# Graph network on one core: two blends moved into DRAM sums, destination statistics spread out, six-row pieces, and a reordered attention loop

## The edit

- Dense rows are laid out so that a partition holds six neighbouring rows of a pair in one piece of 2,304 bytes, not two pieces of 1,152.
- In `all1` and `all3` the last sum is no longer made on VectorE: SyncE stores `n` (in `all3`, `n + x`), and GpSimd then issues a DMA that adds `z * (h - n)` to these rows in DRAM.
- Destination rows are gathered bit by bit from the opening pass on, their statistics are taken one tile per unit in `all1`, and the moments of all edges are made at the end of `all1`, one step per unit; `edge1` takes none. All but three units of source statistics lie in the opening pass.
- In attention the query is multiplied by the edge projection in the backward pass; `Z + 1e-6` is made on ScalarE; the sums turned back have a PSUM bank of their own; keys and values are projected two units ahead and scored one ahead; moments are made in two blocks, not in five.

```diff
         def rows(u, w):
-            return table[bass.ds(start, w * U), :].rearrange("(w p j) c -> p w (j c)", p=P, j=J)
+            return table[bass.ds(start, w * U), :].rearrange("(p w j) c -> p w (j c)", w=w, j=J)
...
                 def store(s, i, k):
-                    sp.wait_ge(blended, s.first + u + w)
+                    if not s.adds:
+                        sp.wait_ge(blended, s.first_blend + u + w)
+                    elif s.adds_x:
+                        sp.wait_ge(n_and_x, s.first_x + u + w)
+                    else:
+                        sp.wait_ge(n_ready, s.first + u + w)
...
             @block.gpsimd
+                def add_pair(s, u):
+                    w, k, turn_no = min(2, s.units - u), u % R, u // R
+                    slot = s.pair(k)
+                    pool.wait_ge(stored[slot], s.stores_before[slot] + s.stored_by * (turn_no + 1))
+                    pool.wait_ge(zdiff_done, s.first + u + w)
+                    for dest in s.dests:
+                        pool.dma_start(dest(u, w), pair_of(diff, s, k, w), accum_op=ALU.add).then_inc(added[slot], 16)
...
-                gather(dst_h, x, dst_safe, got_x_dst)
+                for p in range(all1.padded() // 2):
+                    gather_destinations(pool, min(EARLY_DST + 13 * p // 8, E_TILES), min(EARLY_DST + 13 * (p + 1) // 8, E_TILES))
+                    add_pair(all1, 2 * p)
                 all_stored(all2)
                 gather(src_h, h1, src_row, got_h[0])
                 all_stored(all3)
-                gather(src_h, h2, src_row, got_h[1])
+                for p in range(all3.padded() // 2):
+                    gather(src_h, h2, src_row, got_h[1], range(min(7 * p // 4, E_TILES), min(7 * (p + 1) // 4, E_TILES)))
+                    add_pair(all3, 2 * p)
...
                 def take_diff(s, i, k):
+                    if s.adds or s.after is not None and s.after.adds and R * i + k < R:
+                        wait(dve, added[s.pair(k)], s.adds_before[s.pair(k)] + 16 * s.adds * i)
...
                 def finish(s, i, k):
-                    if old is not None:
+                    if old is not None and not old[0].adds:
                         blend(*old)
...
+                        if s is all1 and (not isinstance(i, int) or STATS_TILE0 <= u < STATS_END):
+                            destination_stats(i, k)
                         if s is all1 and isinstance(i, int):
-                            edge_stats_at(u - STATS_FROM)
-                        if s is edge1:
-                            edge_stats_at(u + STATS_AHEAD)
+                            edge_moments_at(u)
...
+                def query_with_edges(n):
+                    mine = q_all[:, BACK_ORDER[n] * J:(BACK_ORDER[n] + 1) * J, :]
+                    dve.wait_ge(q_copied, n + 1)
+                    dve.wait_ge(e_in[n % NORM_RING], 16 * (n // NORM_RING + 1))
+                    nc.vector.tensor_tensor(mine, e[n % NORM_RING][:].rearrange("p (j c) -> p j c", j=J), mine, ALU.mult).then_inc(query_made, 1)
...
+                def z_of(u):
+                    act.wait_ge(back_done, u + 1)
+                    wait(act, mix_done, u - 1)
+                    nc.scalar.activation(z_inv[u % 2][:], by_tile(back, M_COLS)[:, :, C:M_COLS], ACTF.Identity, bias=small[:]).then_inc(z_added, 1)
...
+                for u in range(EDGE_UNITS):
+                    if u:
+                        carry(u - 1)
+                    messages(u)
+                    if u + 1 < EDGE_UNITS:
+                        key_by_query(u + 1)
+                        scores(u + 1)
+                    if u:
+                        mix_up(u - 1)
+                    for later in range(SRC_ENDS[0] + 2 * u, min(SRC_ENDS[0] + 2 * u + 2, EDGE_UNITS)):
+                        source_stats(later)
+                    if u == 6:
+                        source_moments(1)
```

More of the change, by code:

```diff
@@ L48 @@
 RING = 8
+DST_RING = 4
 DEEP_RING = 12
@@ L169, in build @@
         src_got = [sem(f"src_got{k}") for k in range(RING)]
-        got_x_dst = sem("got_x_dst")
+        dst_got = [sem(f"dst_got{k}") for k in range(DST_RING)]
         got_h = [sem(f"got_h{i}") for i in range(ROUNDS - 1)]
@@ L193, in gather_sources, with gather_destinations @@
                                              ).then_inc(src_got[u % RING], 16)
-        EARLY_GATHERS = 9
+        def gather_destinations(pool, first, last):
+            for t in range(first, last):
+                u = t // J
+                if t % J == 0:
+                    wait(pool, dst_got[u % DST_RING], 16 * J * (u // DST_RING))
+                gather(dst_h, x, dst_safe, dst_got[u % DST_RING], (t,))
+        EARLY_GATHERS, EARLY_DST = 9, 18
         with phase() as st:
@@ L311, in stats_to_moments, with root_half, root_seed, newton_step @@
                                            op0=ALU.mult, op1=ALU.add).then_inc(step, 1)
+        def root_half(m, step):
+            nc.vector.tensor_scalar(m[:, DELTA].bitcast(I32), m[:, VAR].bitcast(I32), 1, None, ALU.arith_shift_right).then_inc(step, 1)
+        def root_seed(m, step):
+            nc.vector.tensor_scalar(m[:, RSTD].bitcast(I32), m[:, DELTA].bitcast(I32), -1.0, float(0x5F3759DF), ALU.mult, ALU.add).then_inc(step, 1)
+        def newton_step(m, n, step):
+            if n == 0:
+                made = nc.vector.tensor_tensor(m[:, DELTA], m[:, RSTD], m[:, RSTD], ALU.mult)
+            elif n == 1:
+                made = nc.vector.scalar_tensor_tensor(out=m[:, DELTA], in0=m[:, DELTA], scalar=-0.5, in1=m[:, VAR], op0=ALU.mult, op1=ALU.mult)
+            else:
+                made = nc.vector.scalar_tensor_tensor(out=m[:, RSTD], in0=m[:, DELTA], scalar=1.5, in1=m[:, RSTD], op0=ALU.add, op1=ALU.mult)
+            made.then_inc(step, 1)
@@ L313, in invert_root, with moment_shift, stats_to_moments @@
+        def moment_shift(m, step):
+            nc.vector.scalar_tensor_tensor(out=m[:, SHIFT], in0=m[:, MEAN], scalar=-0.5, in1=m[:, RSTD],
+                                           op0=ALU.mult, op1=ALU.mult).then_inc(step, 1)
+        def stats_to_moments(dve, s, m, step, done):
+            moment_sums(m, s, step)
+            dve.wait_ge(step, done + 3)
+            moment_squares(m, step)
+            dve.wait_ge(step, done + 5)
+            moment_variance(m, step)
         def invert_root(dve, m, step, done, only=None):
-            half, seed = m[:, DELTA].bitcast(I32), m[:, RSTD].bitcast(I32)
@@ L316, in invert_root @@
-            nc.vector.tensor_scalar(half, m[:, VAR].bitcast(I32), 1, None, ALU.arith_shift_right).then_inc(step, 1)
+            root_half(m, step)
             dve.wait_ge(step, done + 1)
[L318 to L325, removed]
@@ L326, in invert_root @@
-            dve.wait_ge(step, done + 11)
+            root_seed(m, step)
+            for n in range(3 * NEWTON):
+                dve.wait_ge(step, done + 2 + n)
+                newton_step(m, n % 3, step)
+            done += 2 + 3 * NEWTON
+            dve.wait_ge(step, done)
             if only is not None:
                 nc.vector.tensor_tensor(m[:, RSTD], m[:, RSTD], only, ALU.mult).then_inc(step, 1)
-                dve.wait_ge(step, done + 12)
-            nc.vector.scalar_tensor_tensor(out=m[:, SHIFT], in0=m[:, MEAN], scalar=-0.5, in1=m[:, RSTD],
-                                           op0=ALU.mult, op1=ALU.mult).then_inc(step, 1)
+                dve.wait_ge(step, done + 1)
@@ L333, in build @@
+            moment_shift(m, step)
         MEAN, DELTA, VAR, RSTD, SHIFT = range(5)
@@ L456, in _ @@
                         nc.vector.tensor_scalar(order[v % 2][:], apart[v % 2][0:RANK_COLS + 1, 0:U], 256.0, -1.0, ALU.min, ALU.max).then_inc(ordered, 1)
-                    if u % STATS_EVERY == 0 and 0 <= u - STATS_LAG < STATS_EVERY * STATS_BESIDE:
+                    if u % STATS_EVERY == 0 and u >= STATS_LAG:
                         source_stats(dve, (u - STATS_LAG) // STATS_EVERY)
@@ L493, in decode_ranks @@
                     nc.vector.tensor_tensor(src_row[:], rows_found[:], src_idx[:], ALU.add).then_inc(decoded, 1)
+                for u in range((DENSE_UNITS - 1 - STATS_LAG) // STATS_EVERY + 1, EDGE_UNITS):
+                    source_stats(dve, u)
                 decode_ranks()
@@ L539, in _, with __init__ @@
                 gather_sources(pool, EARLY_GATHERS, E_TILES)
+                gather_destinations(pool, 0, EARLY_DST)
         until_all1.close()
         class Stage:
-            def __init__(self, units, dests, rows=None, weight=None, x_rows=None, x_here=False, norm=False):
-                self.units, self.dests, self.rows, self.weight, self.x_rows, self.x_here, self.norm = units, dests, rows, weight, x_rows, x_here, norm
+            def __init__(self, units, dests, rows=None, weight=None, x_rows=None, x_here=False, norm=False, adds=False):
```

(129 more changed lines are left out.)

254 lines of the change are left out of this document (93 added, 161 removed).

## The program it belongs to

```python
h = jnp.maximum(_layernorm(x, axis=-1), 0.0)
for i in range(3):                       # gated graph layer
    m = h @ weight[i]
    agg = jax.ops.segment_sum(m[src], dst, num_segments=N_NODES)
    gi, gh = agg @ w_ih.T + b_ih, h @ w_hh.T + b_hh
    i_r, i_z, i_n = jnp.split(gi, 3, axis=-1)
    h_r, h_z, h_n = jnp.split(gh, 3, axis=-1)
    r, z = sigmoid(i_r + h_r), sigmoid(i_z + h_z)
    n = jnp.tanh(i_n + r * h_n)
    h = (1.0 - z) * n + z * h
x = x + h
h = jnp.maximum(_layernorm(x, axis=-1), 0.0)
# edge attention, 8 heads of 12: K, V of src, Q of dst, E of the edge
score = jnp.exp(jnp.clip((K[src] * Q[dst] / sqrt(12) * E).sum(-1, keepdims=True), -5.0, 5.0))
wV = jax.ops.segment_sum(V[src] * score, dst, num_segments=N_NODES)
Z = jax.ops.segment_sum(score, dst, num_segments=N_NODES)
x = x + wV / (Z + 1e-06)
```

## The kernel as it stood

| | |
|---|---|
| time, median of 3 runs | 1682.28 us (1678.31 to 1690.41) |
| profiled execution | 1682.91 us, span 1681.2 us, granted clock 0.88 |
| busy: PE, DVE, ACT, POOL | 1419.0, 1448.8, 922.4, 610.8 us |
| DMA queue of SyncE (q1) | 177,747 packets, 214.16 MB, 42.2% of 16 engines |
| DMA queue of GpSimd (q0) | 19,008 packets, 28.24 MB, 6.8% of 16 engines |
| first and last product of a gate (L966) | 178.8 us, 1358.0 us |

### One profiled run, no edit

How to read it: one execution, slowest core, us unless ns; L and a number is a source line. 1 busy time by engine, 2 the same in 40 slices (tenths; PEclk the granted TensorE clock), 3 DMA queues, 4 the chain that set the end, 5 groups by cost and what they waited for, 6 DMA issues and landing times. The chain is left out here.

```text
span 1681.2 us, 26583 instructions
## 1 busy us (share of the span) xinstructions
PE 1419.0 (84%) x6450; PEld 1057.7 (63%) x6450; DVE 1448.8 (86%) x3479; ACT 922.4 (55%) x1963; POOL 610.8 (36%) x603
## 2 busy tenths in 40 slices
PE   4997899999788899999999999999999926646773
PEld 2443666666566677777777776666667726644552
DVE  3778799999988889999987799999988857778885
ACT  1222888888766667777733466666633315533330
POOL 6770777100000017760000057740000017766665
PEclk9756899999999999999999999999999965566555
DMA  7995566544311146765543388887743225322220
GB/s 186 305 292 174 155 182 179 156 140 141 109 53 57 59 132 199 205 194 163 173 151 120 116 246 252 253 242 215 219 146 125 85 63 148 90 55 78 83 70 22
DMA packets 206309, 253.67 MB, mean 151 GB/s; under 512 B 24523, under 2 KB 182215, under 8 KB 206221
## 3 DMA queue, kind: packets, MB, share of 16 engines
q1 hardware_dynamic: 177747, 214.16, 42.2%
q0 software_dynamic: 19008, 28.24, 6.8%
q10 hardware_dynamic: 9466, 10.27, 2.1%
HBM read 171.18 MB, written 82.38 MB: 151 GB/s over the span
## 5 line engine op out<-in xcount | busy, mean ns | idle before, releaser
L810 PE MATMUL gates<-w_h,h_t 97*128 97x288 f32 x2952 | 852.3, 414 | 32.2 <-DVE n L966 31.6
L810 PEld LDWEIGHTS gates<-w_h,h_t 97*128 97x128 f32 x2952 | 525.6, 191 | 171.3 <-DVE n L966 62.3
L876 ACT ACTIVATE rz<-gates 128x576 f32<-128x576 f32 x492 | 317.9, 646 | 353.5 <-PE gates L814 184.2
L183 POOL DMA_INDIRECT src_h<-h_table,src_row x198 | 203.5, 1028 | 608.6 <-DMA h_table<-n 548.9
L966 DVE TENSOR_TENSOR n<-gates,rz 128x288 f32<-128x288 f32 x492 | 247.1, 502 | 85.9 <-ACT rz L876 79.9
L824 ACT ACTIVATE h_t<-turn 96x384 f32<-96x384 f32 x492 | 234.6, 477 | 28.9 <-PE turn L779 28.6
L779 PE MATMUL turn<-ident,rows_a 128*96 128x128 f32 x1083 | 179.8, 274 | 32.4 <-issue 32.2
L642 POOL DMA_INDIRECT src_h<-out,src_row x99 | 94.2, 951 | 293.3 <-DMA out<-dst_h 253.8
L999 DVE TENSOR_TENSOR diff<-rz,diff 128x576 f32<-128x576 f32 (+1 forms) x249 | 196.9, 791 | 0.0
L814 PE MATMUL gates<-w_f,agg_t 97*128 97x288 f32 x594 | 196.5, 413 | 0.0
L779 PEld LDWEIGHTS turn<-ident,rows_a 128*96 128x96 f32 x1083 | 127.1, 127 | 105.0 <-issue 56.7
(11 more groups left out here) (168 smaller groups left out, 1626.7 us busy)
## 6 DMA issues: line engine op xcount, KB each, us to landing
h_table<-n SPq DMA_DIRECT2D x162, 288.0 KB, 2.5
rows_a<-h_table SPq DMA_DIRECT2D x162, 288.0 KB
x_rows<-in_x SPq DMA_DIRECT2D x65, 288.0 KB
rows_a<-in_x SPq DMA_DIRECT2D x65, 288.0 KB
rows_b<-in_x SPq DMA_DIRECT2D x65, 288.0 KB
out<-n SPq DMA_DIRECT2D x65, 288.0 KB, 3.6
run_marks<-goes_on SPq DMA_DIRECT2D x48, 288.0 KB, 3.7
att_goes_on<-goes_on SPq DMA_DIRECT2D x33, 156.0 KB
```

Source lines behind the costliest of these rows:

```text
L183: nc.gpsimd.indirect_dma_start(dest[:, t], None, table, bass.IndirectOffsetOnAxis(ap=idx[:, t:t + 1], axis=0)).then_inc(done, 16)
L810: last = nc.tensor.matmul(gates[par][:, j, 0:G3], h_t[par][:, P * j:P * (j + 1)], w_h[:], start=True, stop=True)
L876: nc.scalar.activation(rz[:, s.slot(k)], gates[(s.first + k) % 2][:, :, C:G3], ACTF.Sigmoid).then_inc(rz_ready, 1)
```

## Expected

The prediction took VectorE to set the pace of the first and third dense stages, with GpSimd scatters near their limit in attention. 18 + 20 + 32 + 20 + 5 = 95 us off 1682 us: forecast 1590 us, between 1555 and 1640 us.

## Timing with the edit

Run time went down by 4.5%.

The kernel after takes 1607.63 us (median of 4 runs, 1606.48 to 1609.91) against 1683.49 us before (1678.31 to 1690.41): ratio 0.9549, 95% interval 0.9511 to 0.9586. The profiled execution has a span of 1607.0 us (1681.2 us before).

What follows compares the result with a forecast made beforehand.

Steps and rivals of the forecast that it cites:

- First dense stage: First dense stage: blend leaves VectorE, about 0.7 us per pair; 99 statistics tiles enter, about 0.2 us each; 18 us gain.
- Third dense stage: Third dense stage: without the blend the pace can fall to the second's 1.8 us; 20 us counted of 26 us.
- First edge stage: First edge stage: without statistics and moments, 5.0 us a unit nears the second's 3.6 us; 46 us at most, 32 counted.
- Attention: Attention loop: separate bank and shorter VectorE list shorten it, GpSimd scatters being near their limit; about 20 us gain.
- Opening pass: Opening statistics pass: longer pieces should give 5 us.
- The way to the other side: Third dense stage: adding transfers at three times a plain store's DMA time cost 130 us, ending near 1730 us; slower 0.07.
- Longer pieces: Larger contiguous pieces in row transfers, counted only in the opening statistics pass, for 5 us.

## Review

### Why the forecast was right, and where its terms were off

The forecast was 1590 us, between 1555 and 1640 us; the kernel takes 1607.6 us, 76 us less than before, where 92 us were forecast. The main cause was named rightly: work on VectorE set the pace of the first and third dense and of the first edge stage, and the change took it out of their way. These three stages are shorter by 23.3, 15.3 and 29.1 us, 67.7 of the 74.2 us between the two profiles. With the blend alone put back on VectorE the kernel took 1666.6 us, with the statistics of the destinations alone put back in the first edge stage 1627.4 us. That the total came within 18 us of the forecast is in part luck: attention and the opening pass gave 17 us less than counted, the third dense and the first edge stage 8 us less, the first dense stage 5 us more.

- **First dense stage, 18 us forecast, 23.3 us measured.** With the blend alone put back the stage took 296.0 us, without it 257.9 us: its removal was worth 38.1 us. The work that moved in cost about 15 us (296.0 us against 281.2 us before, both with the blend). The forecast had 0.7 us for each of 65 pairs, 46 us, which is too high, and 99 tiles of statistics at 0.2 us, 20 us, where 36 of the 99 lay in this stage before: only 63 moved in. It took off some more for ScalarE. ScalarE, TensorE and VectorE are now all near full, at 141, 149 and 150 us in a stretch of 150 us, and the DMA engines cost nothing here: with the adding transfers made plain writes their share fell from 1.02 to 0.78, and the stage took 257.0 us.
- **Third dense stage, 20 us forecast of 26 us possible, 15.3 us measured.** The step that failed is that the stage would come nearly down to the second dense stage's pace; the DMA engines came first. Their share rose from 0.80 to 1.07, and VectorE waited 15.5 us for stores and 6.3 us for additions to land. With the adding transfers made plain writes, the sum left out, the stage took 239.2 us, the second dense stage's 240.4 us: the adding transfers cost it 17 us.
- **First edge stage, 32 us forecast, 29.1 us measured.** The cause was named rightly. With the statistics of the destinations put back the stage took 145.4 us in place of 118.8 us, and the granted clock in it fell from 1.00 to 0.89 again. The way to the size was not right: the forecast read a slow pace of 5.0 us a unit and took it to hold for a part of the stage. The trace with the statistics put back shows an ordinary pace of 3.2 to 4.6 us a unit and three stops, of 11.3, 11.1 and 10.8 us a unit, where a block of moments stands on VectorE and TensorE waits behind it. The 30 us of the kernel before that the forecast read its pace from held one such stop.
- **Attention, 20 us forecast, 8.2 us measured.** The step that failed is the path: the forecast looked at the loop alone, and named the scatters on GpSimd as the limit that leaves 20 us there. The loop gave more, 26.6 us (from 179.8 to 153.2 us), while VectorE had 30 us less to do in it; that this made it shorter is read from the trace, and no run tried it. The scatters follow VectorE's sums by 0.8 us; their limit was set too tight, since one took 0.98 us in place of the 1.17 us that the forecast read, but it is near: they fill 3.9 of 4.2 us a unit. What the forecast left out lies ahead of the loop, which lost 17.9 us. A buffer of run marks now waits until its query is multiplied, so the next marks came too late: VectorE stood 24.7 us for them. And the statistics of 25 source units, not 8, come before the first product. With eight such buffers in place of four the kernel took 1591.7 us, 15.9 us less, and attention was 26.2 us shorter than before: the term would have been reached, and passed.
- **Opening pass, 5 us forecast, 0.5 us longer.** With two pieces again it took 185.9 us in place of 178.5 us, so longer pieces may save up to 7 us here; with the longer pieces in place, runs differ by 4 us (178.5 to 182.8 us), so this is not shown. What took it back was not isolated; 18 more gathers and nine more units of source statistics lie in that pass, where in the trace all 33 units of them end before the first dense stage begins.
- **The way to the other side** was the adding transfer: three times a plain store's DMA time and 1730 us. It was the right thing to fear, with the wrong size. In the third dense stage it took 195.6 ns for 2,304 bytes where a plain write from the same queue took 90.4 ns (half of 180.8 ns for 4,608 bytes), 2.2 times as much, and it cost 17 us in that stage and nothing in the first. The Trainium skill states on the page "DMA: Bandwidth & Descriptors", section "Rules for kernel authors", that an accumulating DMA reads its destination and writes it later. That fits a dearer packet, but the page gives no cost, and no run here tells the addition from the smaller packets that it goes in.
- **Longer pieces** were counted for the opening pass alone. They pay where the DMA engines are full: with two pieces of 1,152 bytes again the third dense stage lengthened by 18.1 us, more than it had gained. Without the adding transfers they did next to nothing there (269.7 us with the blend back on VectorE, 271.3 us before).

The row of buffers, the statistics, the pieces and the blend were each put back or changed alone. The changes inside the attention loop and the gathers spread over the first and third dense stage were not.

### What to carry to other kernels

Find the stage's own limit first: the same removed operation was worth 38 us in one stage and 14 us in another, because the engine that came next was a different one, and in the second it was the DMA engines that the change itself had loaded. A slow pace read from a window can be a few stops among ordinary steps: 18 short operations in the wrong place held a stage for about 7 us, three times. When work moves to an earlier point, ask which buffers it now holds and for how long: four buffers were enough for a scan and too few for a scan with a product behind it, which hid 16 us. Add up what a shorter loop sends ahead of itself before counting its gain.

### What the runs showed of the hardware

- In the third dense stage adding transfers took 195.6 ns for a packet of 2,304 bytes and 113.4 ns for one of 1,152, plain ones 96.8 and 54.0 ns: there, doubling a piece made the same bytes cheaper by 10% (plain) and 14% (adding). These times go with the load: over the whole kernel without adding transfers, plain packets of 2,304 bytes took 115.7 ns, and over the kernel before those of 1,152 took 61.0 ns, 5% apart per byte; an adding packet took 230.4 ns in the first dense stage. The DMA share read from packet times can pass 1 (1.02 to 1.13) and yet set no pace, as in the first dense stage.
- Plain writes of neighbouring rows from GpSimd's queue went out as packets of 4,608 bytes, twice a partition's piece, where adding ones kept 2,304.
- In the first edge stage with its statistics put back, TensorE stood for 4.72 us; in the next 7 us it was busy throughout at a granted clock of 0.63, between its two levels of 1.2 and 2.4 GHz, where it was 1.00 in the 20 us of ordinary steps before.
- In the attention loop the granted clock rose from 0.59 to 0.73 of full speed though TensorE's busy share stayed the same (119.0 of 180 us, then 100.0 of 153 us), and a pass of the key and value projection fell from 483 to 424 ns on average. What brought it was not tried.
